# First layer of a fused kernel: D times x written into the accumulator by ScalarE, and the inputs of the state update made by VectorE

**Profile.** One profiled execution on the slowest core, in us unless ns is written; L12 is line 12 of the kernel. 1 busy time (PEld: TensorE's weight loads), 2 busy tenths in 40 slices (PEclk: granted clock), 3 DMA queues, 4 the chain that ended last, 5 costly groups with the idle time before them and its releaser, 6 DMA issues. The chain is left out here.

```text
span 4601.6 us, 55285 instructions
## 1 busy us (share of the span) xinstructions
PE 4014.9 (87%) x19160; PEld 2832.7 (62%) x19160; DVE 2828.3 (61%) x5096; ACT 1688.9 (37%) x2714; POOL 948.1 (21%) x1049
## 2 busy tenths in 40 slices
PE   2699999999999999999967999999911999999998
PEld 1566666666666666666635666666611777777776
DVE  5576667776667776667635666666665544555553
ACT  1344444444444444444432222222200444444442
POOL 3122222222223222222220000000111122212221
PEclk9799999999999999999988999999955999999999
DMA  8222222222222222222220111111112455555553
GB/s 313 104 94 85 88 95 99 84 97 92 91 94 97 88 96 90 93 98 93 85 86 17 56 57 57 56 57 59 64 49 61 135 142 145 158 159 149 142 144 83
DMA packets 162510, 454.55 MB, mean 99 GB/s; under 512 B 21784, under 2 KB 24168, under 8 KB 161856
## 3 DMA queue, kind: packets, MB, share of 16 engines
q1 hardware_dynamic: 143824, 402.47, 25.0%
q0 software_dynamic: 18416, 48.55, 4.9%
HBM read 372.00 MB, written 79.44 MB: 98 GB/s over the span
## 5 line engine op out<-in xcount | busy, mean ns | idle before, releaser
L596 PE MATMUL ring<-xnh,wt 128*128 128x512 f32 x1152 | 487.2, 423 | 12.7 <-ACT xnh L743 6.5
L597 PE MATMUL ring<-xnl,wt 128*128 128x512 f32 x1152 | 460.8, 400 | 0.0
L598 PE MATMUL ring<-xnh,wt 128*128 128x512 f32 x1152 | 460.5, 400 | 0.0
L706 PE MATMUL ring<-wcf,yb 128*128 128x512 f32 x1024 | 457.7, 600 | 0.0
L970 DVE TENSOR_TENSOR es<-es,gm 128x512 f32<-128x512 f32 x256 | 253.4, 995 | 313.2 <-ACT es L803 313.2
L932 DVE SCALAR_TENSOR_TENSOR cv<-raw,cw,cv 128x512 f32<-128x512 f32 x432 | 354.7, 821 | 92.4 <-ACT cv L779 76.9
L1848 ACT CAST wdh<-wdr 128x1024 fp32r<-128x1024 f32 x176 | 184.2, 1048 | 473.4 <-PE psD L1833 288.9
L1918 DVE TENSOR_TENSOR wdl<-wdr,wdh 128x1024 fp32r<-128x1024 f32 x176 | 215.2, 1224 | 177.8 <-ACT wdh L1848 177.8
L706 PEld LDWEIGHTS ring<-wcf,yb 128*128 128x128 f32 x1024 | 190.7, 191 | 215.8 <-issue 215.8
L1946 DVE TENSOR_TENSOR al<-av,ah 128x512 fp32r<-128x512 f32 (+1 forms) x176 | 121.9, 693 | 325.2 <-ACT ah L1865 325.2
L596 PEld LDWEIGHTS ring<-xnh,wt 128*128 128x128 f32 x1152 | 222.9, 194 | 117.5 <-issue 43.5
(11 more groups left out here) (308 smaller groups left out, 8167.1 us busy)
## 6 DMA issues: line engine op xcount, KB each, us to landing
wt<-win_split SPq DMA_DIRECT2D x288, 512.0 KB, 3.2
wdr<-in_w_down SPq DMA_DIRECT2D x176, 512.0 KB, 3.8
wur<-in_w_up SPq DMA_DIRECT2D x32, 682.5 KB, 5.4
rows<-xrow SPq DMA_DIRECT2D x64, 272.0 KB, 2.1
gx<-in_x_ch SPq DMA_DIRECT2D x8, 2048.0 KB, 14.2
xc<-in_x_ch SPq DMA_DIRECT2D x16, 1024.0 KB, 5.0
xres<-in_x_tok SPq DMA_DIRECT2D x64, 256.0 KB, 3.6
tokens<-xres SPq DMA_DIRECT2D x64, 256.0 KB, 2.1
```

The source lines that it names most:

```text
L596: nc.tensor.matmul(out[:, :], wt[:, s, 0, q], xnh[:, i, :], start=(i == 0), stop=False)
L597: nc.tensor.matmul(out[:, :], wt[:, s, 0, q], xnl[:, i, :], start=False, stop=False)
L598: mm = nc.tensor.matmul(out[:, :], wt[:, s, 1, q], xnh[:, i, :], start=False, stop=(i == KC - 1))
L706: mm = nc.tensor.matmul(out[:, :], yb[:, d, :], wcf[:, d, :], start=(d == 0), stop=(d == NZ - 1))
```

**Old kernel.**

| what | us |
|---|---|
| median of three runs (lowest, highest) | 4608.3 (4603.83, 4615.76) |
| profiled execution: time, span | 4603.82, 4601.6 |
| PE busy in the span | 4014.9 (87%) |
| stretch 400 to 2200 of the span (first layer): PE, DVE, ACT, POOL busy | 1693.33, 1253.68, 816.84, 464.18 |
| ACT `es` from the ring, then exp, mean of each | 0.593, 0.631 |
| ACT square of `yb` (`Osq`), mean | 1.046 |
| ACT copy into `bd`, mean of one of two | 0.608 |
| ACT tanh of 128x512 in `h4`, `h5`, mean | 0.627 |
| DVE `xdt`, mean of one of two per chunk | 0.680 |
| DVE `ce`, mean | 2.873 |
| DVE `gm` and `bt`, means | 0.279, 0.212 |
| DVE `es` times `gm`, 128x512, one between 1226.69 and 1227.38 without GpSimd work beside it | 0.69 |
| POOL `xw`, mean | 1.904 |

**Reference program.**

```python
def step(h, inp):
    xt, dtt, Bt, Ct = inp
    dA = jnp.exp(dtt * A)
    h = h * dA[..., None, None] + jnp.einsum('bh,bhp,bs->bhps', dtt, xt, Bt)
    y = jnp.einsum('bhps,bs->bhp', h, Ct)
    return (h, y)
_, ys = lax.scan(step, h0, xs)
y = ys.transpose(1, 0, 2, 3) + D[None, None, :, None] * xh
y = y.reshape(Bb, Ltok, D_INNER)
y = y * jax.nn.silu(z)
```

**Change tried.** The eight diagonal products leave TensorE. ScalarE writes D times x into the accumulator with eight copies of 128x128, each scaled by a column of D, after the chunk's exps for `ce` and ahead of its first `es`; `yo` waits for them. Two products at the start set up the accumulator's two banks once. `xw` is no longer made by GpSimd from the whole `xdt`: VectorE makes it in two halves straight from the transposed x in the ring, one behind each half of `xdt`, with a weight that is multiplied once per block (`wd`). A ring bank is free only when its `xw` half is made.

```diff
-                    for d in range(NZ):
-                        nc.vector.tensor_scalar(ddiag[:, d, :], ident[:, :], dcol[:, d:d + 1], None, ALU.mult)
...
-        PE_ORDER = "e0 xa xb e1 gb a0 F1 a1 dx yo F2 d0 a2 Oss Oout d1 a3 F3 d2 st F4 d3 F5".split()
+        PE_ORDER = "e0 xa xb e1 gb a0 F1 a1 yo F2 d0 a2 Oss Oout d1 a3 F3 d2 st F4 d3 F5".split()
-        ACT_ORDER = "e0 e1 a0 F0 Osq bd F1 a1 F2 a2 F6 a3 F3 F4 F5".split()
+        ACT_ORDER = "e0 e1 dx a0 F0 Osq bd F1 a1 F2 a2 F6 a3 F3 F4 F5".split()
-        POOL_ORDER = "s0 xw Ot dec F1 Or F2".split()
+        POOL_ORDER = "s0 Ot dec F1 Or F2".split()
...
-                    if s == "xw":
-                        actP.wait(pool, t, "wend")
-                        dveB.wait(pool, t, f"xb_{c}")
-                        prev(peB, pool, t, "st", c)
-                        w = smb[:, p, WEND, c * NH:(c + 1) * NH].unsqueeze(2).to_broadcast([P, NH, HD])
-                        poolB.inc(nc.gpsimd.tensor_tensor(xw[:, :].rearrange("p (h d) -> p h d", h=NH), xdt[:, :].rearrange("p (h d) -> p h d", h=NH), w, ALU.mult), f"xw_{c}")
...
-                    if s == "dx":
-                        prev(dveO, pe, t, "yg", c)
-                        for d in range(NZ):
-                            mm = nc.tensor.matmul(psY[:, d * P:(d + 1) * P], ddiag[:, d, :], xs[:, p, d, tok], start=(d % 4 == 0), stop=False, skip_group_check=True)
                     if s == "yo":
                         dveB.wait(pe, t, f"ce_{c}")
                         actB.wait(pe, t, f"bd1_{c}")
+                        actB.wait(pe, t, f"dx_{c}")
...
+                for i in range(2):
+                    mm = nc.tensor.matmul(psY[:, i * 512:(i + 1) * 512], ones[:, :], wcf[:, 0, :], start=True, stop=True)
+                mm.then_inc(y_init, 1)
...
+                    if s == "dx":
+                        if mode == FIRST and c == 0:
+                            act.wait_ge(y_init, 1)
+                        prev(dveO, act, t, "yg", c)
+                        if c == 0:
+                            dveA.wait(act, t, f"s{NZ-1}")
+                        for d in range(NZ):
+                            ins = nc.scalar.activation(psY[:, d * P:(d + 1) * P], xs[:, p, d, c * P:(c + 1) * P], ACT.Copy, scale=dcol[:, d:d + 1])
+                        actB.inc(ins, f"dx_{c}")
...
+                    elif n == "wd":
+                        actP.wait(v, t, "wend")
+                        dveP.inc(nc.vector.tensor_tensor(smb[:, p, WEND, :], smb[:, p, WEND, :], smb[:, p, DTV, :], ALU.mult), "wd")
...
+                        w = smb[:, p, WEND, c * NH + 8 * j:c * NH + 8 * j + 8].unsqueeze(2).to_broadcast([P, 8, HD])
+                        dveB.inc(nc.vector.tensor_tensor(half_h(xw[:, j * 512:(j + 1) * 512]), half_h(bank("B", f"{s}_{c}")[:, :]), w, ALU.mult), f"w{s[1]}_{c}")
```

More of the change, by code:

```diff
@@ L85, in first_layer @@
         dtb = sb("dtb", [NH, 1])
-        ddiag = sb("ddiag", [P, NZ, P])
+        dcol = sb("dcol", [P, NZ])
+        y_init = sem("y_init")
         bd = sb("bd", [P, NZ, P])
@@ L107, in first_layer @@
             bnv = sb0("bnv", [P, KC])
-            dcol = sb0("dcol", [P, NZ])
             rmsw = sb0("rmsw", [P, DIN // P])
@@ L328, in first_layer @@
                     units.append(("O", f"{s[1:]}_{(c - 1) % CH}"))
-                elif s not in ("dx", "yo", "d0", "d1", "d2", "d3"):
+                elif s not in ("yo", "d0", "d1", "d2", "d3"):
                     units.append(("B", f"{s}_{c}"))
@@ L365, in first_layer @@
         dveA = Count(sem("dve_a"), sum((dve_names.get(u, []) for u in flat(DVE_ORDER, DVE_FILL)), []))
-        dveP = Count(sem("dve_p"), "mx d2 rc s q p15 p13 p11 p9 p7 p5 p3 p1 dt da csb w hi r1 mid r2 lo csT csN".split())
+        dveP = Count(sem("dve_p"), "mx d2 rc s q p15 p13 p11 p9 p7 p5 p3 p1 dt da csb w hi r1 mid r2 lo csT csN wd".split())
         dveZ = Count(sem("dve_z"), [f"zs{d}" for d in range(NZ)])
-        dveB = Count(sem("dve_b"), per_chunk("xa", "xb", "gm", "bt", "ce", "m0", "m1", "m2", "m3"))
+        dveB = Count(sem("dve_b"), per_chunk("xa", "wa", "xb", "wb", "gm", "bt", "ce", "m0", "m1", "m2", "m3"))
         dveO = Count(sem("dve_o"), per_chunk("sa", "yg", "rv", "o1", "o2"))
@@ L374, in first_layer @@
         actZ = Count(sem("act_z"), [f"th{d}" for d in range(NZ)])
-        actB = Count(sem("act_b"), per_chunk("E0", "E1", "n0", "x0", "bd0", "bd1", "n1", "x1", "n2", "x2", "n3", "x3"))
+        actB = Count(sem("act_b"), per_chunk("E0", "E1", "dx", "n0", "x0", "bd0", "bd1", "n1", "x1", "n2", "x2", "n3", "x3"))
         actO = Count(sem("act_o"), per_chunk("sq"))
@@ L378, in first_layer @@
         poolP = Count(sem("pool_p"), ["s0"])
-        poolB = Count(sem("pool_b"), per_chunk("xw", "dec"))
+        poolB = Count(sem("pool_b"), per_chunk("dec"))
         poolO = Count(sem("pool_o"), per_chunk("t4", "t2", "t1", "r"))
@@ L571, in free @@
                     elif kind == "B":
-                        count, event = {"e0": (actB, "E0"), "e1": (actB, "E1"), "xa": (dveB, "xa"), "xb": (dveB, "xb"), "gb": (dveB, "bt"),
+                        count, event = {"e0": (actB, "E0"), "e1": (actB, "E1"), "xa": (dveB, "wa"), "xb": (dveB, "wb"), "gb": (dveB, "bt"),
                                         "st": (dveO, "sa")}.get(name[:2]) or (actB, f"n{name[1]}")
@@ L687, in stage_b @@
                     if s == "st":
-                        poolB.wait(pe, t, f"xw_{c}")
+                        dveB.wait(pe, t, f"wb_{c}")
                         pairs = xw[:, :].rearrange("p (q u d) -> p u q d", q=NZ, u=2)
@@ L947, in stage_b @@
                             prev(peB, v, t, "d3", c)
-                            prev(poolB, v, t, "xw", c)
+                            prev(peB, v, t, "st", c)
                             if c == 0:
-                                dveP.wait(v, t, "csN")
+                                dveP.wait(v, t, "wd")
                         half_h = lambda x: x.rearrange("p (h d) -> p h d", d=HD)
```

**Forecast.** TensorE was taken to bound the first layer, busy 1693 of 1800 us. Start shifts summed to +2.4 us per block, about +38 over 16 blocks, less a little absorbed by later waits: 4640 us, between 4600 and 4680.

**After the run.** The edit cost 1.8% of the run time.

The changed kernel takes 4689.6 us (median of four runs, 4688.8 to 4691.4) where the kernel before takes 4607.7 us beside it: the ratio is 1.0176, 95% interval 1.0158 to 1.0194. It is slower by 82 us. The profiled execution's span is 4688.3 us for 4601.6 us.

A forecast was written before the change was run, and what follows sets the result against it.

The forecast's parts named there:

- the direction: Whole kernel: slower, chance 0.66; within 0.3% had 0.18, faster by over 0.3% had 0.16.
- what TensorE waits for: Chunks 1 and 3: diagonal products only filled waits, 2.26 and 1.34 us more; ScalarE's later state copy decides the start.
- the prices of the pieces: ScalarE's eight copies 2.0 to 2.3 us, product with z to state copy's end about 5.6, VectorE's decay product about 1.4.
- The later start of the state product: TensorE, chunks 1 and 2: state copy ends at 1216.0 for 1214.80 and 1247.2 for 1246.02, +1.2 us each.
- chunk 3 and chunk 0: State product's start: chunk 3 +1.9 us from the later state copy; chunk 0 -1.9 us, its two projections covering ScalarE's chain.
- start terms: Shifts of the state product's start in chunks 0 to 3: -1.9, +1.2, +1.2, +1.9 us; sum +2.4 us per block.
- The step that failed: TensorE, first layer: what counts is when each chunk's state product can start; only those shifts summed, +2.4 us per block.
- the late release: Rival in the state-copy-earlier run: only 7 us of TensorE waits per block go, 113 us in all, time about 4577 us.

**Why the prediction was right on the direction and wrong on the size.**

**The main cause.** Moving the eight diagonal products to ScalarE puts 2.41 us of copies ahead of the state copy that TensorE needs. TensorE then stands idle for 6.1 us in chunk 1 and 3.0 us in chunks 2 and 3, its granted clock falls from 1.00 to 0.50, and the same work behind each wait takes longer: from the state product to the output product the four chunks of a block take 30.15 us for 24.37, which is 92 us over 16 blocks, where the kernel lost 82 us. With the same waits filled by float32 products that nobody reads, the clock stayed at 1.00 in nearly all chunks, that work took 24.03 us, and the changed kernel went from 4689.6 to 4591.8 us. ScalarE's part of the change alone took 4692.0 us (median); VectorE's part alone took 4572.2 us, 34 us less than the kernel before.

**Right: what TensorE waits for.** The prediction said that in chunks 1 and 3 the diagonal products only filled a wait, and that the state copy at the end of ScalarE's chain would release TensorE instead. The trace names it in chunk 1: 6.08 us of idle, released by the state copy; in chunks 2 and 3 that copy ends 0.10 us before the state product starts. With the state copy moved ahead of two other pieces of the chain, the first decay pair and the square, the changed kernel took 4600.4 us.

**Right: the prices of the pieces.** Eight copies were put at 2.0 to 2.3 us and took 2.41; from the product with z to the end of the state copy 5.6 us were forecast, and chunk 1 took 5.7. VectorE's decay product without GpSimd beside it was put at about 1.4 us and took 1.21. The later start of the state product was put at 1.2 us in chunks 1 and 2 and measured 1.47 and 1.17, counted from the chunk's first product.

**Wrong, but small: chunk 3 and chunk 0.** Chunk 3 was to start its state product 1.9 us later; it starts 1.04 us sooner within the chunk, because VectorE is less behind there: its product with z ends 2.1 us after the chunk's first product, where it ended 5.3 us after it before. That GpSimd no longer makes `xw` is not the main reason: with ScalarE's part alone, where GpSimd still makes it, the product with z ends at 2.2 us, with VectorE's part alone at 4.5 us. That TensorE's longer chunks give VectorE time to catch up would fit; no run shows it by itself. Chunk 0 was to gain 1.9 us and gained 0.78: its two projections ran at half clock behind a wait of 1.76 us. At full clock, in a profiled execution of ScalarE's part alone, the stretch to its state product took 10.46 us, 2.3 us less than the 12.7 us of the kernel before at full clock. All the start terms together came to +0.83 us per block, 13 us, where +2.4 us, 38 us, was forecast.

**The step that failed.** The prediction held that what counts is when TensorE can start the state product, and summed only the shifts of that start, +2.4 us per block. It took the work behind the start as unchanged, and gave no reason. That work was 5.78 us per block longer, a term the sum did not have. The direction was right by luck: the terms that the sum did have measured 13 us more at the starts, and the rest of the chunks took 14 us less, which is no change; with the waits filled and the clock kept up, the changed kernel took 4591.8 us, a little less than the 4602.3 us of the kernel before beside it. What made the kernel slower is the term that was left out. Two rows of the kernel before could have warned: a mean clock of 0.98 over the stretch 400 to 2200 us and not 1.00, and, behind the same 2.26 us wait in chunk 1, a clock of 1.00 in one block and 0.51 in another. The diagonal products, 2.05 us in chunk 1, stood between two waits there. With D times x left out of the kernel before and nothing in its place, chunk 1 waited 4.64 us without a break and its state product took 3.78 us for 2.05; of 76 us won at the starts, 55 were lost behind them, and the kernel took 4590.3 us for 4602.3.

**What stays open.** The changed kernel with ScalarE's part alone had one execution at 4636.6 us and four at about 4692 us; the shorter one keeps full clock in chunk 0, the longer ones were not profiled. Why chunk 0 runs at half clock behind 1.76 us of wait in the changed kernel and at full clock behind 1.77 us there is not known. Moving the state copy forward was to tell the clock from the late release and did not, as VectorE's decay product became the last wait in chunks 1 and 3.

**What to carry to other kernels.**

When work leaves an engine whose clock follows its load, look at where that work stood: a product inside a wait costs no time, and may be what keeps the clock up for the work behind it. Price a new wait on TensorE twice, once as idle time and once as the same instructions at half clock behind it. An addition to a chain of another engine is to be put behind the piece that TensorE waits for, not ahead of it.

**What the runs showed of the hardware that was not expected.**

The same wait can end either way. Behind 2.26 us in chunk 1 of the kernel before, the stretch to the output product took 4.88 us in seven of twelve chunks and 6.52 us in five; behind 0.9 us, after about 5.1 us of repeated products of 51 rows in bf16, it took 4.85 us in three of twelve chunks and 6.2 to 7.8 us in nine. With products of 128 rows in float32 in the same place, and no wait behind them, it was 4.85 to 4.88 us in all twelve. So the clock could fall though the profile counts TensorE as busy for 5.13 of the 6.00 us before. Whether the kind of product, its rows or the last 0.9 us made the difference, these runs do not tell.
